# Edge products of a graph layer: v and u of two batches in the two row halves of TensorE's array, z in five half-tile banks

### What is the reference?

```python
e_in = concat([innode, outnode])            # x of node j, x of node i: for each of 128 x 128 edges
node2edge = relu(e_in @ W_e1 + b_e1)        # 128 -> 128
edge2edge = relu(node2edge @ W_e2 + b_e2)   # 128 -> 128
out = einsum('bij,bijh->bjh', adj, edge2edge)
out = relu(out @ W_n1 + b_n1)
out = relu(out @ W_n2 + b_n2)
out = concat([x, out]) @ W_out + b_out
result = layernorm(x + out)                 # x: 64 x 128 x 64, adj: 64 x 128 x 128, all f32
```

### What does the change do?

The features of x are 64 rows, and the bias row of before made them 65. Now two batches lie one above the other in 128 partitions (two_x), the weights twice (two_w), and v and u of batch k come from array rows 64k to 64k + 63, each batch into a bank of its own in side_ps; half of b_e1 is added to both v and u where ScalarE saves them. node_bank becomes the second of those banks, so z has five banks of half a tile instead of six. The first part is made after tile 6 instead of tile 8 and saved at pair 2 instead of pair 4; x_ones is still loaded, per group with the adjacency of the node layer. What is left out below is renaming, semaphores and the last tile's banks.

```diff
-Z_RING = 3
+Z_BANKS = 5
...
-PE_VU, PE_ROWS = (8, 29, 52, 84), 21
-ACT_VU, ACT_ROWS = ((0, 4), (1, 7), (3, 3), (5, 3)), (1, 3)
+PE_VU, PE_ROWS = (6, 29, 52, 84), 21
+ACT_VU, ACT_ROWS = ((0, 2), (1, 7), (3, 3), (5, 3)), (1, 3)
...
-        edge_sb = sb("edge_sb", [H, H + 1])
-        w_e2, b_e2 = edge_sb[:, 0:H], edge_sb[:, H:H + 1]
+        edge_sb = sb("edge_sb", [H, H + 2])
+        w_e2, b_e2, b_e1 = edge_sb[:, 0:H], edge_sb[:, H:H + 1], edge_sb[:, H + 1:H + 2]
+        two_w = sb("two_w", [2 * F, 2 * H])
+        two_x = sb("two_x", [2 * F, len(PARTS), N])
+        half_b_e1 = sb("half_b_e1", [H, 1])
...
-        z_ps = ps("z_ps", [H, Z_RING, TJ, N])
+        z_ps = ps("z_ps", [H, Z_BANKS, HALF, N])
         act_bank = ps("act_bank", [H, BANK])
+        side_ps = ps("side_ps", [H, 2, BANK])
+        node_bank = side_ps[:, 1]
         first_ps = act_bank[:, 0:2 * N]
         first_sums = act_bank[:, 2 * N:4 * N].rearrange("p (s n) -> p s n", s=2)
-        node_bank = ps("node_bank", [H, BANK])
...
-        def z_of(tile):
-            return z_ps[:, tile % Z_RING]
+        def z_of(tile, half):
+            return z_ps[:, (2 * tile + half) % Z_BANKS]
+
+        def z_bank_freed(tile, half):
+
+            return 2 * tile + half - Z_BANKS + 1
...
-            return vu[:, (b - 1) // 2, 0, (b - 1) % 2, :] if b else first_vu[:, 0, :]
+            return vu[:, (b - 1) // 2, (b - 1) % 2, 0, :] if b else first_vu[:, 0, :]
 
         def u_of(b):
-            return vu[:, (b - 1) // 2, 1, (b - 1) % 2, :] if b else first_vu[:, 1, :]
+            return vu[:, (b - 1) // 2, (b - 1) % 2, 1, :] if b else first_vu[:, 1, :]
...
-                some = slice(*PARTS[part])
-                sp.dma_start(x_sb[:, some], x_ones[:, some]).then_inc(x_in[part], DMA)
+                sp.dma_start(two_x[:, part], x_two[:, part]).then_inc(x_in[part], DMA)
...
+                sp.dma_start(x_sb[:, some], x_ones[:, some]).then_inc(out_x_in[g], DMA)
...
-                if t == 5:
-                    sp.dma_start(x_sb[:, 0:1], x_ones[:, 0:1]).then_inc(x0_in, DMA)
+                if t == 4:
+                    sp.dma_start(two_w[:], w_two).then_inc(two_w_in, DMA)
                     x_part(0)
...
-                src = node_bank[:].rearrange("p (s b n) -> p s b n", s=2, b=2)[:, :, 0:hi - lo, :]
-                nc.scalar.activation(vu[:, part, :, 0:hi - lo, :], src, ACT.Copy).then_inc(vu_saved, 1)
+                act.wait_ge(half_b_set, 1)
+                src = side_ps[:, 0:hi - lo, 0:2 * N].rearrange("p b (s n) -> p b s n", s=2)
+                nc.scalar.activation(vu[:, part, 0:hi - lo], src, ACT.Identity, bias=half_b_e1[:]).then_inc(vu_saved, 1)
...
+            nc.vector.tensor_scalar(half_b_e1[:], b_e1, 0.5, None, ALU.mult).then_inc(half_b_set, 1)
...
-                for side, w in enumerate((w_v, w_u)):
-                    ins = nc.tensor.matmul(node_bank[:, side * 2 * N:(side * 2 + hi - lo) * N], w,
-                                           flat(x_sb[:, lo:hi]), start=True, stop=True)
+                if part == 0:
+                    pe.wait_ge(two_w_in, DMA)
+                for side in range(2):
+                    for k in range(hi - lo):
+                        rows_k = slice(k * F, (k + 1) * F)
+                        ins = nc.tensor.matmul(side_ps[:, k, side * N:(side + 1) * N],
+                                               two_w[rows_k, side * H:(side + 1) * H], two_x[rows_k, part],
+                                               start=True, stop=True)
                 ins.then_inc(vu_done, 1)
...
-                if tile >= Z_RING:
-                    pe.wait_ge(z_free, freed(tile - Z_RING, half))
+                if z_bank_freed(tile, half) > 0:
+                    pe.wait_ge(z_free, z_bank_freed(tile, half))
                 at = tile % 2 * TJ + half * HALF
                 y = y_ring[:, pair % Y_RING, at:at + HALF, :]
-                z = z_of(tile)[:, half * HALF:(half + 1) * HALF, :]
+                z = z_of(tile, half)
...
+        x_mine = x_t[:, mine]
+        x_two = np.concatenate([x_mine[:, 1::2], x_mine[:, [2, 4, 6, 0]]])
```

More of the change, by code:

```diff
@@ L38, with build_gnn @@
 DVE_NORM = (29, 30, 30, 31, 31)
-def build_gnn(nc, x_ones, adj_t, adj_n, adj_first, pack, edge_pack, node_pack, out_pack, out):
+def build_gnn(nc, x_ones, x_two, w_two, adj_t, adj_n, adj_first, pack, edge_pack, node_pack, out_pack, out):
     K, B, N = x_ones.shape
@@ L113, in build_gnn @@
         x_in = [sem(f"x_in_{part}") for part in range(len(PARTS))]
+        two_w_in = sem("two_w_in")
+        half_b_set = sem("half_b_set")
+        out_x_in = [sem(f"out_x_in_{g}") for g in range(len(GROUPS))]
         adj_nat_in = [sem(f"adj_nat_in_{g}") for g in range(len(GROUPS))]
         neg_b_set = sem("neg_b_set")
-        x0_in = sem("x0_in")
         root_in_set = sem("root_in_set")
@@ L186, in dev_ps @@
             if g == LAST:
-                return z_of(ALL)[:, HALF, 0:2 * F]
+                return z_of(ALL, 1)[:, 0, 0:2 * F]
             return node_bank[:, 2 * N:2 * N + 2 * F]
@@ L191, in std2 @@
             if g == LAST:
-                return z_of(ALL)[:, HALF + 1, 0:2]
+                return z_of(ALL, 1)[:, 1, 0:2]
             return node_bank[:, 2 * N + 2 * F:2 * N + 2 * F + 2]
@@ L455, in edges @@
                     last = n + paired(tile, n)
-                    e = z_of(tile)[:, n:last + 1, :]
+                    e = z_of(tile, half)[:, n - half * HALF:last + 1 - half * HALF, :]
                     if tile == ALL - 1 and n >= TJ - LATE:
-                        e = z_of(ALL)[:, n - TJ + LATE:last + 1 - TJ + LATE, :]
+                        e = z_of(ALL, 0)[:, n - TJ + LATE:last + 1 - TJ + LATE, :]
                     ins = nc.vector.scalar_tensor_tensor(
@@ L550, in z_half @@
                                      ).then_inc(z_ready, 1)
-                    pe.wait_ge(z_free, freed(ALL - Z_RING, 0))
-                    nc.tensor.matmul(rows(z_of(ALL)[:, 0:LATE]), w_e2, rows(y[:, early:]), start=True, stop=True
+                    pe.wait_ge(z_free, z_bank_freed(ALL, 0))
+                    nc.tensor.matmul(rows(z_of(ALL, 0)[:, 0:LATE]), w_e2, rows(y[:, early:]), start=True, stop=True
                                      ).then_inc(z_ready, 1)
@@ L562, in node_product @@
                     pe.wait_ge(adj_nat_in[g], DMA)
-                    if g == 0:
-                        pe.wait_ge(x0_in, DMA)
+                    pe.wait_ge(out_x_in[g], DMA)
                     if g < LAST:
@@ L571, in node_product @@
                     else:
-                        pe.wait_ge(z_free, freed(ALL - Z_RING, 1))
+                        pe.wait_ge(z_free, z_bank_freed(ALL, 1))
                         for k, b in enumerate(GROUPS[g]):
@@ L641 @@
     for_u = np.concatenate([w_e1[:features], row(L0_gnn_b_e1)])
-    edge_pack = np.concatenate([np.asarray(L0_gnn_W_e2), column(L0_gnn_b_e2)], axis=1)
+    edge_pack = np.concatenate([np.asarray(L0_gnn_W_e2), column(L0_gnn_b_e2), column(L0_gnn_b_e1)], axis=1)
+    w_sides = np.concatenate([w_e1[features:], w_e1[:features]], axis=1)
+    w_two = laid(np.concatenate([w_sides, w_sides]))
     w_out, b_out = np.asarray(L0_gnn_W_out), row(L0_gnn_b_out)
@@ L655 @@
         adj_first = np.broadcast_to(adj_rows, (FIRST_TILES, hidden, adj_rows.shape[2]))
-        in_maps.append({"x_ones": laid(x_ones[:, mine]), "adj_t": laid(adj_t[mine]), "adj_n": laid(adj_n[:, mine]),
+        x_mine = x_t[:, mine]
+        x_two = np.concatenate([x_mine[:, 1::2], x_mine[:, [2, 4, 6, 0]]])
+        in_maps.append({"x_ones": laid(x_ones[:, mine]), "x_two": laid(x_two), "w_two": w_two, "adj_t": laid(adj_t[mine]), "adj_n": laid(adj_n[:, mine]),
                         "adj_first": laid(adj_first), "pack": laid(pack), **weights})
```

### What did one profiled run look like?

The page is one execution under the profiler, slowest core; times in us unless marked ns, Lnnn a source line. Parts: engine busy times, 40 slices in busy tenths (PEclk is TensorE's granted clock), DMA queues, the critical chain, the costliest instruction groups (busy, mean ns, idle before and its releaser), DMA issues.

```text
span 246.5 us, 3885 instructions; the slowest of 8 cores (245.3 to 246.5 us)
## 1 busy us (share of the span) xinstructions
PE 239.1 (97%) x613; PEld 109.5 (44%) x613; DVE 234.7 (95%) x1318; ACT 234.6 (95%) x917; POOL 224.0 (91%) x77
## 2 busy tenths in 40 slices
PE   8999999999999999999999999999999999999982
PEld 5444333434434454444445445444444545444441
DVE  2998899999989999999999999999999999999993
ACT  5899989999999999999999999999999999999992
POOL 2999599999999999999999999999999999999300
PEclk9999999999999999999999999999999999999997
DMA  6998999999999999999999999999999999992000
GB/s 150 312 289 302 315 322 310 347 306 277 332 298 282 312 324 298 336 303 316 307 324 315 313 290 312 330 312 310 311 316 316 290 321 324 284 329 114 1 0 11
DMA packets 12475, 68.78 MB, mean 279 GB/s; under 512 B 2395, under 2 KB 3746, under 8 KB 4770
## 3 DMA queue, kind: packets, MB, share of 16 engines
q1 hardware_dynamic: 12450, 68.53, 88.8%
HBM read 68.26 MB, written 0.26 MB: 278 GB/s over the span
## 4 chain that ended last, share of the span: by engine, by line
PE 55%; DMA 21%; DVE 10%; ACT 8%; SPq 3%; issue 2%; POOL 0%; POOLq 0%; ACTq 0%
PE z_ps L546 51%; DMA adj_wide<-adj_t 21%; DVE prod L459 6%; ACT prod L334 4%; ACT y_ring L324 3%; DVE z_ps L459 3%; SPq L214 2%; PE node_bank L593 1%; PE node_bank L521 1%; PE node_bank L584 1%; PE node_bank L576 1%; PE node_bank L580 1%; PE node_bank L556 0%; DVE y_out L489 0%; DVE std L478 0%
## 5 line engine op out<-in xcount | busy, mean ns | idle before, releaser
L546 PE MATMUL z_ps<-y_ring,edge_sb 128*128 128x512 f32 x510 | 223.9, 595 | 0.6 <-DVE prod L459 0.4
L285 POOL TENSOR_TENSOR y_ring<-vu 128x2048 f32<-128x2048 f32 x56 | 200.3, 3626 | 2.5 <-ACT vu L315 2.5
L459 DVE SCALAR_TENSOR_TENSOR prod<-z_ps,neg_b_e,adj_wide 128x256 f32<-128x256 f32 x392 | 168.0, 482 | 2.9 <-DMA adj_wide<-adj_t 2.6
L546 PEld LDWEIGHTS z_ps<-y_ring,edge_sb 128*128 128x128 f32 x510 | 93.6, 190 | 119.1 <-issue 75.8
L324 ACT ACTIVATE y_ring<-y_ring 128x2048 f32<-128x2048 f32 x62 | 119.6, 1929 | 1.6 <-POOL y_ring L285 1.0
L334 ACT ACTIVATE prod<-prod 128x128 f32<-128x128 f32 x392 | 106.8, 343 | 2.9 <-DVE z_ps L459 1.8
L334 ACT ACTIVATION_READ_ACCUMULATOR prod<-prod 128x1 f32 x392 | 76.2, 203 | 0.0
L459 DVE SCALAR_TENSOR_TENSOR z_ps<-z_ps,neg_b_e,adj_wide 128x128 f32<-128x128 f32 x240 | 75.2, 357 | 0.0
L459 DVE DVE_READ_ACCUMULATOR z_ps<-z_ps,neg_b_e,adj_wide 128x1 f32 x240 | 34.5, 144 | 0.0
L459 DVE DVE_READ_ACCUMULATOR prod<-z_ps,neg_b_e,adj_wide 128x1 f32 x392 | 33.5, 85 | 0.0
L285 POOL TENSOR_TENSOR y_ring<-first_vu 128x2048 f32<-128x2048 f32 x6 | 21.5, 3613 | 4.1 <-ACT first_vu L382 4.1
(11 more groups left out here) (65 smaller groups left out, 45.5 us busy)
## 6 DMA issues: line engine op xcount, KB each, us to landing
adj_wide<-adj_t SPq DMA_DIRECT2D x60, 1024.0 KB, 32.3
adj_wide<-adj_first SPq DMA_DIRECT2D x8, 512.0 KB, 9.5
adj_nat<-adj_n SPq DMA_DIRECT2D x3, 128.0 KB, 30.6
x_sb<-x_ones SPq DMA_DIRECT2D x3, 65.0 KB
out<-y_out SPq DMA_DIRECT2D x3, 64.0 KB, 31.5
node_sb<-node_pack SPq DMA_DIRECT2D x1, 161.0 KB, 31.5
adj_nat<-adj_n SPq DMA_DIRECT2D x2, 64.0 KB, 27.8
first_pack<-pack SPq DMA_DIRECT2D x1, 97.5 KB
```

The lines of the kernel that those rows point to most:

```text
L285: nc.gpsimd.tensor_tensor(y, each_v, each_u, ALU.add).then_inc(y_sum, 1)
L459: ins = nc.vector.scalar_tensor_tensor(out=prod[:, tile % P_RING, n:last + 1, :] if paired(tile, n) else e, in0=e, scalar=neg_b_e2[:], in1 ...
L546: nc.tensor.matmul(rows(z), w_e2, rows(y), start=True, stop=True).then_inc(z_ready, 1)
```

### How long did it take before?

| | before |
|---|---|
| time, median of 3 runs | 251.17 us (250.21 to 298.58) |
| time of the profiled execution | 248.26 us |
| its span on the slowest core | 246.5 us (cores 245.3 to 246.5) |
| busy PE / VectorE / ScalarE / GpSimd | 239.1 / 234.7 / 234.6 / 224.0 us |
| HBM traffic | 279 GB/s mean, 68.78 MB |
| chain that ended last | PE 55%, DMA 21%, DVE 10%, ACT 8% |

### Faster or slower?

The kernel now needs 2.1% more time.

The change took 256.14 us median (255.48 to 256.29 in 4 runs) against 251.12 us before: ratio 1.0207, 95% interval 1.0172 to 1.0242. It is slower, by about 2%; whether by more or by less than 2% the interval leaves open.

A forecast was written before the change was run, and what follows sets the result against it. The prediction took VectorE to set the pace, with TensorE only tying. From 251.2 us it took 0.7 won at the end and added 0.4 lost to loads, other terms 0: 250.9 us, range 249.0 to 253.2 us.

The forecast's parts named there:

- What bounds the kernel: Where the change acts, VectorE sets the pace; five waits for adjacency, 2.6 us in all, none for TensorE, which only ties.
- Cost of the loads: DMA queues: 128 KB of weights and 256 KB of doubled x take 1.4 us at 279 GB/s; 0.4 us lost.
- The share of place: DMA queues: about a third of the added load time lies ahead of VectorE's last adjacency wait, 0.4 us lost.
- The z ring: TensorE's z banks: five half-tile banks for six cut its lead by 0.86 us; four banks of lead still cover bursts: 0.
- The named way to the slower side: TensorE's lead already used up in places; about twelve bursts cost up to 0.45 us each, 256.5 us; over 2% slower: 0.06.
- GpSimd 2.5 us earlier, 0.7 us won at the end: First part after tile 6: GpSimd up to 2.5 us earlier; of ScalarE's 1.0 us end waits, 0.7 us won.
- v and u in two row halves: TensorE: two-batch parts fall from 0.86 us to about 0.45 us, 0.4 us three times; VectorE waited for none: about 0.

### Why was the prediction wrong?

The forecast was 250.9 us, no change; the kernel took 256.14 us against 251.12. Main cause: the adjacency transfers, on which VectorE waits up to about 100 us, came later, held up by the five added loads of doubled weights and doubled x and, in a smaller part, it seems, by the two inputs in HBM that hold them. The kernel before with these loads and inputs added and nothing reading them took 1.0224 of its time (1.0167 to 1.0281): a loss of the whole size without any change of compute. In the profiles VectorE's wait for adjacency grew from 1.1 to 4.9 us in the mean of the cores and from 2.6 to 9.0 us on the slowest, as much as the spans grew.

The loads are the larger part. With the same loads added to the kernel before, but read from an input that was there already, the mean span of its cores was 2.9 us longer (± 1.0); the change with its loads so taken and without its two inputs took 1.0121 of the time before (1.0068 to 1.0174). The inputs as such have a share that is less sure: the kernel before with them unread took 1.0108 (1.0049 to 1.0168), but with the weights loaded besides only 1.0025 (0.9968 to 1.0083). In the mean over the cores these two lie 1.1 us (± 1.0) and 1.4 us (± 0.7) over before.

- **What bounds the kernel.** Said: VectorE sets the pace and TensorE only ties with it. Right, and the runs bear it out: VectorE waited for z in one profile only, that of the change with its first part late, 0.2 and 0.3 us on two of eight cores. But its 2.6 us of waits for adjacency were read as a small sum, where they were the sign that a second resource was at its limit. The queues were 0.99 to 1.01 busy from 14 to 90 us and moved 312.5 GB/s, of which VectorE needs 299 for adjacency alone.
- **Cost of the loads.** Said: 384 KB at 279 GB/s are 1.4 us, a third of it ahead of VectorE's last wait, 0.4 us lost. This is the term that failed. Loads and inputs without the rest of the change cost 2.24% (1.67 to 2.81), 5.6 us. The share ahead was not far off: by the kernels' lines the small loads issued up to 60 us grow by 158 KB net of the 384, some 40%. It is the price by bytes that fails. A delay is per core and its size varies from run to run, and the time is that of the worst of eight: in the four executions of the change the slowest core stood 3.9 us over the mean of the cores, in those of before 2.2 us. And a delay in this stretch is not made up, as VectorE was busy for 149.8 of the 150 us from 90 to 240 us before. That short rows take longer than their bytes may add to it, but is not shown: the records of the packets of 512 and 1,024 B sum to 67 us before and 106 us after on core 0 (68 and 99 in the mean of the cores, 2.0 us over 16 queues), yet to 80 us in the mean in the kernel with the shorter ring alone, which has the packets of before. On core 0 the 7,706 packets of 8 KB, nearly all of them adjacency, went from a mean of 411 to 432 ns besides, 9.9 us over 16 queues; what slowed them is open.
- **The inputs.** No term stood for them, and their share was put at nothing: that arrays nobody reads could slow the reading of others was not thought of. The run with them alone puts it at about 1% (0.5 to 1.7), the one with the weights loaded besides at 0.25% (-0.3 to 0.8).
- **The share of place.** The thought that only what stands ahead of the last wait counts is borne out as far as the noise allows: the same loads issued after 130 us gave 1.0111 (1.005 to 1.0172), against 1.0108 for the unread inputs alone.
- **The z ring.** Said: the lead of TensorE covers it, 0. Confirmed: with five half-tile banks alone the kernel took 1.0027 of the time (0.9979 to 1.0076). The named way to the slower side, TensorE's lead used up and 256.5 us, came within 0.4 us of the measured time and missed the cause: the ring alone did not give it.
- **GpSimd 2.5 us earlier, 0.7 us won at the end.** GpSimd's wait went: batch 1's first sum starts at 25.95 us instead of 28.53. But the 0.7 us rested on a misread line. ScalarE's two waits for GpSimd, 1.0 us in all, are not at the end and not for the last sums; they are the relu waiting for y, at 11.8 and 61.2 us, before the change (start, us, what, idle before it):

```profile
11.78 1.91 ACT L324 ACTIVATE y_ring<-y_ring 128x2048 f32<-128x2048 f32 x1 [0.68 <-POOL y_ring L285]
...
61.22 1.91 ACT L324 ACTIVATE y_ring<-y_ring 128x2048 f32<-128x2048 f32 x1 [0.35 <-POOL y_ring L285]
```

The longer one stands ahead of the part that was moved, and is still there after:

```profile
11.75 1.91 ACT L335 ACTIVATE y_ring<-y_ring 128x2048 f32<-128x2048 f32 x1 [0.65 <-POOL y_ring L295]
```

The waits that did go (on core 3 they fell from 2.9 to 0.7 us) gave no time: span less the wait for adjacency is 244.7 us before and 245.1 us after in the mean of the cores.
- **v and u in two row halves.** Said: a two-batch part falls from 0.86 to about 0.45 us, without value for the time. It fell to 0.65 us, and the one-batch part rose from 0.45 to 0.64. TensorE's part in the chain after:

```profile
110.27 0.65 PE side_ps L537 x8
...
168.24 0.64 PE side_ps L537 x4
```

Eight products take as long as four: the halves do run at once. What is lost is at the way in. The weight loads around the two-batch part, after (start, us, what, idle before):

```profile
110.20 0.52 PEld L537 LDWEIGHTS side_ps<-two_x,two_w 64*128 64x128 f32 x8 [0.76 <-issue]
```

and before:

```profile
102.43 0.19 PEld L521 LDWEIGHTS node_bank<-x_sb,first_pack 65*128 65x128 f32 x1 [0.24 <-issue]
102.86 0.62 PEld L521 LDWEIGHTS node_bank<-x_sb,first_pack 65*128 65x128 f32 x3 [0.24 <-issue]
```

Before, the first load comes at 102.43, 0.4 us ahead of its product and under the z product before it. After, it comes only with its own product at 110.20, 0.76 us after the last load. The one-batch part took 0.64 us instead of 0.45. TensorEngine Tiling (Array Packing) of the Trainium skill, section "Key Properties", says that changing the tiling mode drains TensorE; the 0.2 us by which the one-batch part grew agree with that, but no run changed the mode alone.

What stays open: how unread inputs could slow the transfers (the place of the other arrays in HBM is one possible way, but it was not measured, and only one placement was tried), and how large their share is; how the 1.2% of the change without its inputs divides between the loads and the ring, whose own interval reaches 0.8%; and whether the loads cost by their bytes or by their number of short rows. The earlier first part has no large share: with it back at its old place the mean span of the cores was 250.1 us (± 1.1) against 250.3 in the change.

### What carries over to other kernels?

Where a profile names even a few short waits for transfers, divide what the consumer needs per microsecond by what the queues move in that stretch; with a few per cent of margin, as here, added loads ahead of them can cost several times what their bytes say, and the slowest of the cores sets by how much. Put such loads behind the point where the waits end, or take the data from what is loaded anyway. And when a change adds an input, time the old kernel with that input unread before blaming the new code.

### What did the runs show of the hardware?

- Two more inputs in HBM per core (256 KB and 128 KB, never read) made a kernel whose cores together read some 2.5 TB/s slower by 1.1% (0.5 to 1.7) in one comparison; with one of them loaded besides, it was 0.25% (-0.3 to 0.8). In the mean span of the cores, four kernels with these inputs and no early loads of x lay 1.1 to 1.7 us over before.
- Five early loads of 384 KB in all, from an input already there, made the mean span of the cores 2.9 us longer (± 1.0), where their bytes are 1.3 us at the 300 GB/s of the stretch.
- The same transfers did not move at the same rate on all cores: in 14 to 90 us the cores of one execution moved 298 to 303 GB/s (four cores) and 324 to 334 (the other four), with full queues.
- Products of 64 rows in the two row halves overlapped fully (0.65 us for eight, 0.64 us for four), but the first weight load did not run ahead under the 128-row product before it, as a 65-row load did.
- Cores running the same program drew apart further once transfers were short: the slowest core stood 2.2 us over the mean of the eight in executions of before, 3.9 us in those of the change.
